# Graph layer with segment maximum: loading src and dst on two queues, and the order of signs and OR

**Profile.** How to read it: one execution, slowest core, us unless ns; L and a number is a source line. 1 busy time by engine, 2 the same in 40 slices (tenths; PEclk the granted TensorE clock), 3 DMA queues, 4 the chain that set the end, 5 groups by cost and what they waited for, 6 DMA issues and landing times. The chain is left out here.

```text
span 1312.3 us, 10134 instructions
## 1 busy us (share of the span) xinstructions
PE 345.6 (26%) x1853; PEld 234.7 (18%) x1853; DVE 801.0 (61%) x1640; ACT 153.2 (12%) x450; POOL 811.5 (62%) x851
## 2 busy tenths in 40 slices
PE   4834434312121212121212121212111111112296
PEld 3623322201010101010101010101010110101274
DVE  6999998755454555555555555555555555556375
ACT  2422221000000000000000000000000000000066
POOL 2000000777777777777777777777777777777574
PEclk9967675555555555555555555555555555555599
DMA  4511101566666666666666666665666666666456
GB/s 128 163 40 40 39 20 56 183 213 207 222 202 226 194 228 208 218 201 221 211 211 211 219 203 220 202 223 199 228 200 220 206 218 213 210 216 208 140 173 191
DMA packets 80142, 240.44 MB, mean 183 GB/s; under 512 B 17999, under 2 KB 25534, under 8 KB 80126
## 3 DMA queue, kind: packets, MB, share of 16 engines
q0 software_dynamic: 39984, 109.24, 28.9%
q1 hardware_dynamic: 40142, 131.03, 27.4%
HBM read 124.24 MB, written 115.95 MB: 183 GB/s over the span
## 5 line engine op out<-in xcount | busy, mean ns | idle before, releaser
L404 POOL DMA_INDIRECT ring<-h_rows,nbr_now x782 | 755.8, 966 | 447.2 <-issue 237.9
L940 DVE SCALAR_TENSOR_TENSOR runmax<-runmax,same_now,ring 128x256 f32<-128x256 f32 x782 | 381.4, 488 | 441.2 <-DMA ring<-h_rows,nbr_now 419.7
L556 PE MATMUL tp<-hot_i,hot_p 128*128 128x50 bf16 x782 | 40.9, 219 | 721.8 <-DVE hot_i L917 721.8
L556 PEld LDWEIGHTS tp<-hot_i,hot_p 128*128 128x128 bf16 x782 | 34.8, 119 | 754.0 <-DVE hot_i L917 754.0
L915 DVE TENSOR_TENSOR hot_p<-bp,node_p 128x2176 bf16<-128x2176 f32 x46 | 111.4, 2421 | 4.9 <-issue 4.3
L534 PE MATMUL mm_ps<-w_cat,xt 128*125 128x256 f32 x200 | 103.5, 671 | 22.9 <-ACT xt L457 22.9
L741 DVE TENSOR_TENSOR ring<-ring 128x256 f32<-128x256 f32 (+5 forms) x238 | 106.3, 447 | 3.5
L742 DVE TENSOR_TENSOR ring<-ring 128x256 f32<-128x256 f32 (+5 forms) x238 | 105.4, 443 | 0.0
L457 ACT COPY xt<-xt_ps 128x250 f32<-128x250 f32 x150 | 54.5, 368 | 365.9 <-PE xt_ps L428 316.6
L650 ACT COPY nbr_now<-nbr 128x17 int32 (+1 forms) x46 | 9.4, 207 | 545.2 <-DVE runmax L940 545.0
L534 PEld LDWEIGHTS mm_ps<-w_cat,xt 128*125 128x125 f32 x200 | 57.8, 320 | 52.0 <-ACT xt L457 42.5
(11 more groups left out here) (120 smaller groups left out, 338.2 us busy)
## 6 DMA issues: line engine op xcount, KB each, us to landing
running_max<-runmax SPq DMA_DIRECT2D x92, 640.0 KB
running_max<-runmax SPq DMA_DIRECT2D x46, 512.0 KB
running_max<-runmax SPq DMA_DIRECT2D x46, 384.0 KB, 3.1
ring<-h_rows,nbr_now POOLq DMA_INDIRECT x782, 3.0
x_again<-in_x SPq DMA_DIRECT2D x50, 125.0 KB
runmax<-in_x SPq DMA_DIRECT2D x10, 560.0 KB
h_rows<-runmax SPq DMA_DIRECT2D x10, 560.0 KB
out_y<-base SPq DMA_DIRECT2D x10, 560.0 KB
```

What stands on the lines that cost most here:

```text
L404: pool.indirect_dma_start(ring[:, h * HR + r, :], None, h_dram, bass.IndirectOffsetOnAxis(ap=nbr_now[:, h, r:r + 1], axis=0)).then_inc(s_r ...
L556: ins = pe.matmul(cnt_ps, hot_p[:, h, r, :], hot_i[:, h, r, :], start=False, stop=False, skip_group_check=True)
L940: dve.scalar_tensor_tensor(out=runmax[:, slot, :], in0=runmax[:, slot - 1 if slot else 2 * HR - 1, :], scalar=same_now[:, h, r:r + 1], in1 ...
```

**Timings so far.**

- median of three runs: 1315.1 us (1314.11 to 1316.46)
- the profiled execution's own time: 1314.15 us
- its span in the trace: 1312.3 us
- VectorE busy: 801.0 us (61%)
- GpSimd busy: 811.5 us (62%)
- TensorE matmul busy: 345.6 us (26%)
- ScalarE busy: 153.2 us (12%)
- 782 gathers of h rows (L404): 755.8 us busy, mean 966 ns
- first gather starts: 229.32 us

**Task.**

```python
neighbors_repr = relu(x[dst] @ fc_w + fc_b)
aggregated = segment_max(neighbors_repr, src, num_segments=6250)
aggregated = maximum(aggregated, 0.0)
y = x + concat([x, aggregated], axis=1) @ weights_matrix
out = layernorm(y, axis=-1)        # eps 1e-5, no scale or shift
```

**Change tried.** dst is loaded by ScalarE's queue and src by SyncE's. The three bias rows also move to ScalarE's queue. SyncE's other loads, from the identity on, wait until dst has landed. On VectorE the multiplication by the signs comes ahead of the OR with dst, and the OR works in place on the signed keys.

```diff
         def _(sp):
             sp.dma_start(src_in[0:NP, :], src.rearrange("(p c) -> p c", c=EC)).then_inc(s_src, 16)
-            sp.dma_start(dst_in[0:NP, :], dst.rearrange("(p c) -> p c", c=EC)).then_inc(s_dst, 16)
             sp.dma_start(cst[:, C_SIGN:C_ROW + 1], consts[:, C_SIGN:C_ROW + 1]).then_inc(s_sign, 16)
+            sp.wait_ge(s_dst, 16)
             sp.dma_start(cst[:, C_ID:C_ID + P], consts[:, C_ID:C_ID + P]).then_inc(s_ident, 16)
...
-            sp.wait_ge(s_bias_zero, 1)
-            for row in BIAS_ROWS:
-                sp.dma_start(bias[row:row + 1, :], fc_b.rearrange("(a n) -> a n", a=1)).then_inc(s_bias_ld, 16)
             sp.dma_start(w_cat[:, :, 0:D], fc_w.rearrange("(c p) n -> p c n", c=DC)).then_inc(s_fcw, 16)
             load_x(0)
             load_x(1)
...
             act.sem_inc(s_b_copied, 2)
+            act.dma_start(dst_in[0:NP, :], dst.rearrange("(p c) -> p c", c=EC)).then_inc(s_dst, 16)
+            act.wait_ge(s_bias_zero, 1)
+            for row in BIAS_ROWS:
+                act.dma_start(bias[row:row + 1, :], fc_b.rearrange("(a n) -> a n", a=1)).then_inc(s_bias_ld, 16)
...
             dve.wait_ge(s_sort, 2)
-            dve.wait_ge(s_dst, 16)
-            dve.tensor_tensor(key_bits[0:NP, 0:EC], key_bits[0:NP, 0:EC], dst_in[0:NP, :], ALU.bitwise_or).then_inc(s_sort, 1)
-            dve.wait_ge(s_sort, 3)
             dve.wait_ge(s_sign, 16)
             dve.tensor_scalar(keys[0][:, 0:EC], keys[1][:, 0:EC], cst[:, C_SIGN:C_SIGN + 1], None, ALU.mult).then_inc(s_sort, 1)
+            dve.wait_ge(s_sort, 3)
+            dve.wait_ge(s_dst, 16)
+            first_bits = keys[0].bitcast(I32)
+            dve.tensor_tensor(first_bits[0:NP, 0:EC], first_bits[0:NP, 0:EC], dst_in[0:NP, :], ALU.bitwise_or).then_inc(s_sort, 1)
```

**Predicted.** The prediction took VectorE's sort, waiting for src and dst, to bound the place of the change: 1315.1 us less 4.2 for an earlier first exchange and 0.5 for less GpSimd overlap gave 1310.4 us, range 1307.5 to 1313.2.

**After the run.** Change in run time: -0.28%.

The changed kernel takes 1311.93 us (median of ten runs, 1310.15 to 1314.23); the kernel before, timed beside it again, takes 1316.08 us (median of ten, 1313.93 to 1318.56). The ratio, estimated from all the runs, is 0.9972 with a 95% interval of 0.9961 to 0.9982, so the change is worth 3.7 us (2.4 to 5.1); the two medians lie 4.15 us apart, inside that interval. The profiled execution took 1311.07 us with a span of 1309.3 us, 3.0 us under the span before.

A forecast was written before the change was run, and what follows sets the result against it.

The forecast's parts named there:

- 4.2 us from an earlier first exchange: At the sort's start on VectorE: first exchange at 9.0 to 10 us instead of 13.65, 3.7 to 4.7 us earlier.
- 0.5 us from GpSimd: At the first exchanges: earlier bias rows remove part of the overlap with GpSimd's bias work, about 0.5 us more gained.
- That VectorE's sort bounds the place and passes the shift on whole: From first exchange to program end: VectorE is busy nearly without a gap, gathers wait for sorted keys, so the shift arrives whole.
- That src and dst, left alone, would move at the rate the DMA engines had shown, and be in at about 6.6 us: At the starting loads: holding others back leaves their rate to src and dst, 781 KB; 6.6 to 8 us allowed.
- That the second queue only issues dst a little later: At dst's load: a later issue on ScalarE's queue, covered by allowing 6.6 to 8 us for the landing.
- That the chain would be src, shift, signs, OR, with the first exchange at 9.0 to 10: On VectorE before the sort: src at 6.45 us, shift 0.58, signs 0.86, OR 0.99, gaps about 0.1.
- That the held-back x tiles cost nothing: At TensorE's h products: they start later or about the same time; about 7 us of idle time hides a small delay.
- The forecast's worst case: At TensorE's h products: some 15 us later, overrunning 7 us of slack by 8, giving 1318 us; slower by over 0.2%: 0.05.

**Why the prediction was right, and which of its terms were mis-sized.**

The prediction was 1310.4 us, 4.7 under the kernel before; the changed kernel takes 1311.93 us, 3.7 us less than the kernel before timed beside it (2.4 to 5.1). The main cause of the measured outcome is that SyncE's other loads are held back until dst is in: the sort's first exchange starts at 10.71 us instead of 13.65, and with that wait alone taken out it starts at 13.89 and the kernel is no faster than before (ratio 0.9998, 0.9989 to 1.0008). In the traces' records of single DMA packets, src and dst have about five packets in flight with and without the other loads; beside them, from 6 to 10 us of the kernel before, a packet took 216 ns on average, and with them held back, from 4 to 8 us of the changed kernel, 126 ns. What slows it is not shown.

The forecast added two gains, 4.2 us from an earlier first exchange and 0.5 us from GpSimd; the traces show 2.94 us and nothing. Both misses went the same way, and the stated range, 1307.5 to 1313.2 us, was wide enough to hold them.

**That VectorE's sort bounds the place and passes the shift on whole: right.** First exchange, last exchange and first gather came 2.94, 2.97 and 2.91 us earlier.

**That src and dst, left alone, would move at the rate the DMA engines had shown, and be in at about 6.6 us: wrong.** This is the step that failed. The 202 to 296 GB/s were those of many loads in flight; src and dst themselves moved 76 GB/s from 6 to 10 us of the kernel before. Alone, they moved at 130 GB/s with the engines busy 0.32 to 0.35 of the time and about five packets in flight; src landed at 7.67 us, 1.22 later than the 6.45 taken over from before, and dst by 9.00. With each load cut into 112 and 13 rows, the same bytes took the share to 0.96 and the rate to 368 GB/s, both were in by 6.4 us, and the first exchange started at 9.04. So a load of 125 rows keeps only about a third of the engines busy, and the two loads shared that third. (The forecast also set 781 KB, in units of 1024 bytes, against rates in units of 1000; the loads are 800 KB there, which moves its 6.6 us by less than 0.1.)

The Trainium skill has the rule for this in DMA: Bandwidth & Descriptors, in the section on why a DMA increments its semaphore by 16 and not by 1: a load runs on the largest number of engines, at most 16, that divides the slowest dimension longer than 1 on both sides. An estimate by that rule is 5 engines of 16 for 125 rows, a share of 0.31, and 16 for 112 rows; the traces agree, with a share of 0.32 to 0.35 and about five packets in flight, and with 0.96 and 15 or more.

**That the second queue only issues dst a little later: wrong, but no effect on the time is seen.** dst was issued earlier, at 0.95 us instead of 1.19, and running beside src it delayed src's landing from 6.45 us to 7.67. With dst back behind src on one queue and the hold-back kept, src landed at 6.60, the signs at 9.69 instead of 8.82, dst was in by 9.43 instead of 9.00, and the first exchange started at 11.46 instead of 10.71; yet the kernel kept the gain (ratio 0.9976, 0.9965 to 0.9986), as its sort was 1.38 us shorter. The same page of the Trainium skill says, under Issuing engines are not separate DMA queues, that loads run on the same engines whichever engine issues them; the run with two queues and no hold-back agrees: it took 1313.98 us, and the kernel before, timed beside it, 1313.77.

**That the chain would be src, shift, signs, OR, with the first exchange at 9.0 to 10: late by 0.7 us at the outer end.** Of the 1.71 us between the forecast 9.0 and the measured 10.71, 1.22 are src's later landing and 0.58 a wait for the signs, which land at 8.82 us behind src; the operations and gaps come to 0.09 less. Without that wait the OR could have started about 0.5 us earlier, with dst in by 9.00. The order of signs and OR is worth hardly anything: with the OR first, the kernel gains as much (ratio 0.9974, 0.9964 to 0.9983), and the time from dst's landing to the first exchange is 1.78 us instead of 1.71.

**That 0.5 us of GpSimd's overlap would go: wrong.** The bias rows came 3.36 us earlier (9.44 us instead of 12.80), but so did the exchanges, by 2.94. The first exchange still takes 0.92 us, and the sort takes 210.10 us from first to last exchange, as before (210.13). In the kernel with src and dst on one queue the bias landed at 6.41 us, GpSimd was through by 11.68, and the sort took 208.72. So there was about 1.4 us to gain, if the overlap is its cause, and the change left it where it was.

**That the held-back x tiles cost nothing: right, but by another way.** The forecast's worst case, h products some 15 us later and 1318 us, did not come. The prediction let TensorE's 11.76 us of idle time ahead of the sort's transposes shrink to 7; it grew to 14.48. TensorE's start hung on the bias parts, not on the x tiles, and went from 18.74 to 15.80 us. The x tiles seem to have had little to spare: where the bias came earlier, with src and dst on one queue, TensorE waited for them until 15.89.

**What to carry to other kernels.**

A bandwidth read while many loads are in flight can't be promised to one of them: first ask how many DMA engines the shape of that load occupies, by the busy share of a stretch in which it runs alone. To bring one load in early, hold the others back or spread it over more engines; a second queue with the others still in flight brought nothing here. Work that another engine does beside the critical one is worth moving into one of the critical engine's waits, and the durations of the critical engine's first operations show whether it got there.

**What the runs showed of the hardware that was not expected.**

- Loads of 125 rows of 3200 bytes, two at a time and alone, moved at 130 GB/s with the DMA engines 0.32 to 0.35 busy and about five packets in flight; in parts of 112 and 13 rows they moved at 368 GB/s with 0.96 in their fullest microsecond.
- A packet of 3200 bytes of these loads took 126 ns on average alone and 216 ns beside the other loads of the start, with the same five of its kind in flight.
- The signs are only 4.5 KB, but issued behind src they landed at 8.82 us, and issued behind src and dst on the same queue at 9.69. In the packet records of the changed kernel, 88 of their 128 rows are in by 3.52 us; the other 40, five sixteenths, end between 7.22 and 8.24, behind src's last packet at 7.08. A small load waited for the large ones ahead of it on the engines that they shared.
- The minimum and the maximum of an exchange of 400 elements a row took 0.92 and 0.76 us while GpSimd worked on the bias, and 0.58 and 0.57 once it was idle.
